# One recurrence form in place of three: h as five fp32 products and one sum on every diagonal of up to 92 cells

## The chip, the cores and the metric

One NeuronCore of a Trainium2 chip runs the whole program once. The metric is the device time of one execution in microseconds; lower is better. Engines are named as the profile names them: PE (TensorE, with its weight loads as PEld), DVE (VectorE), ACT (ScalarE), POOL (GpSimd) and SP, which only issues DMAs.

## The reference, cut to what matters

Two layers follow each other. The first is a circular 7 x 7 convolution with gates over a 4 x 128 x 128 x 128 image (stages 1 and 2 of the kernel, untouched here). The second is a two-dimensional LSTM over the 128 x 128 grid, for 4 images and 128 channels. A cell needs the state of its upper and its left neighbour:

```
f0 = sigmoid(pf0 + h_u @ uf0)
f1 = sigmoid(pf1 + h_l @ uf1)
hsum = h_u + h_l
it = sigmoid(pi + hsum @ ui)
ot = sigmoid(po + hsum @ uo)
cp = tanh(pc + hsum @ uc)
c = f0 * c_u + f1 * c_l + it * cp
h = ot * tanh(c)
```

The p terms are x times five other 128 x 128 matrices plus a bias. The result is x + h.

## The kernel before, in words

Stage 3 (`stage3`, L913 on) walks the 255 diagonals of the grid, since all cells of a diagonal are independent. Diagonal d has n cells, 1 up to 128 and back to 1. A diagonal of more than 10 cells (`MERGED`) is done as two *steps*, one for each half of the images, so a step has 2n columns; the 20 diagonals of up to 10 cells are one step of 4n columns. Together 490 steps. While one half is in PE, the other is in ACT and DVE; with a merged step there is no other half.

PE runs, in program order for each step: the bias products (L1131, five where n is at most 40, else four), 15 fp16 products of x (L1123: three for each of five gates, since x and the weights are each split into a high and a low fp16 part), and then the products of h, which wait for the diagonal before. Weights are always a 128 x 128 block, loaded anew for every product. Then ACT takes the sigmoid of f0, f1 and i at once (L1207), the tanh of the candidate (L1211 or L1214), the sigmoid of o (L1217), splits a later x (L1193) and takes tanh of the cell (L1225). DVE makes the cell (L1248, L1253, L1259, L1266), the low part of a later x (L1232), and h with what the next diagonal needs of it. Engines run their own streams in order and meet only at semaphores (`h_done`, `sums_done`, `gates_done`, `act_done`, `cell_done`).

What PE and DVE do with h depends on m, the number of cells of the next diagonal:

- m up to 10, and m above 92: *high, low and sum*. DVE writes h (L1285), its high part (L1288), its low part (L1297) and the sum of neighbours for both parts (L1312); PE does 6 fp16 products of `h_split` for f0 and f1 and 9 of `hsum` for i, c and o.
- m from 11 to 72 (`DIRECT`): *24 fp16 products*. DVE writes the high part straight from the product (L1276), h (L1285) and the low part (L1297); there is no sum, and PE does the products of both neighbours for all gates.
- m from 73 to 92 (`WHOLE`): *five fp32 products*. DVE writes h (L1285) and `h_total`, the fp32 sum of both neighbours (L1307); PE does one fp32 product each for f0 and f1 on `h_rows` (L1144), and one each for i, c and o on `h_total` (L1148). The trace has two records, each with a weight load of its own, for one fp32 product; they are called *passes* here, as an fp16 product is one pass.

`h_done` counts three for a step, and PE, ACT and POOL wait for values that `h_at` and `high_at` work out. POOL adds eight finished diagonals at a time to the output by a DMA (L1102), and from diagonal 128 on clears part of the row buffer first (L1090).

Of the kernel before, what the change touches and what calls it, by code (L numbers as in the profile page):

```python
# [30 lines left out]
ALU = mybir.AluOpType  # L31
# [21 lines left out]
DIAGS = 2 * HW - 1  # L53
# [829 lines left out]
SPLIT_SLOTS = 4  # L883
AHEAD = 3
MERGED = 10
DIRECT = 72
WHOLE = 92
NARROW = 40
GRID = 1.5 * 2.0 ** 13
# [4 lines left out]
def diagonal(d):  # L894

    return max(0, d - (HW - 1)), HW - abs(HW - 1 - d)
# [16 lines left out]
def stage3(nc, prepared, ln, x2_last, out):  # L913
# [7 lines left out]
    steps, before = lstm_steps()  # L921
    last_step_of = {d: k for k, (d, _, _) in enumerate(steps)}
    blocks = [(d0, min(ROWS, DIAGS - d0)) for d0 in range(0, DIAGS, ROWS)]
    with ExitStack() as ctx:
# [15 lines left out]
        h_split = [sb(f"h_split{s}", [P, 2, B, HW + 2], F16) for s in range(2)]  # L940
# [23 lines left out]
        h_done = sem("h_done")  # L964
# [6 lines left out]
        H_STEP, H_BOTH, H_LO = 3, 2, 3  # L971
# [23 lines left out]

        def summed(k):

            d = steps[k][0] + 1
            return d < DIAGS and not MERGED < diagonal(d)[1] <= DIRECT

        def whole(k):

            return summed(k) and DIRECT < diagonal(steps[k][0] + 1)[1] <= WHOLE

        def rounded_product(k):

            return steps[k][0] + 1 < DIAGS and not summed(k)

        def neighbours(k):

            d, b0, b1 = steps[k]
            j0, m = diagonal(d + 1)
            t = h_padded[d // ROWS % H_SLOTS]
            return [t[:, q:q + B * ROWS * HW].rearrange("p (b r i) -> p b r i", b=B, r=ROWS)[:, b0:b1, d % ROWS, j0:j0 + m]
                    for q in range(2)]

        def h_at(k):

            if whole(k):
                return H_STEP * (k + 1)  # L1020
            return H_STEP * k + (2 if rounded_product(k) else 1)

        def high_at(k):

            return H_STEP * k + (1 if rounded_product(k) else 2)

        def sums_through(k):

# [2 lines left out]
        def alternate(k):  # L1031

            return k + 1 < len(steps) and before[k + 1] is not None and before[k + 1] < k
# [81 lines left out]
        @block.tensor  # L1115
        def _(pe):
            pe.wait_ge(states_clear, 1)
            for k, (d, b0, b1) in enumerate(steps):
                i0, n = diagonal(d)
                gate_ps = {g: packed(ps[k % 2][:, q, :], k) for g, q in PS_SLOT.items()}  # L1120

                def product(g, part, w_half, rhs, start=False, stop=False):
                    return pe.matmul(gate_ps[g], w_split[:, w_half, part, GATES.index(g), :], rhs,  # L1123
                                     start=start, stop=stop, skip_group_check=True)

                if k >= 2:
                    pe.wait_ge(act_done, A_STEP * (k - 2) + A_OUT)
                by_matmul = GATES if n <= NARROW else GATES[:NSIG]
                for q, g in enumerate(by_matmul):

                    pe.matmul(columns(ps[k % 2][:, PS_SLOT[g], :], k), w_bias[0:BIAS_ROWS, q * P:(q + 1) * P],  # L1131
                              columns(ones[0:BIAS_ROWS], k), start=(g != "f1"), stop=False, skip_group_check=True)
                pe.wait_ge(x_lo_ready, k + 1)
                x_hi, x_lo = x_half(k, 0), x_half(k, 1)
                for g in PS_SLOT:
                    product(g, 0, 0, x_hi, start=(g not in by_matmul))
                    product(g, 0, 0, x_lo)
                    product(g, 0, 1, x_hi)


                if before[k] is not None and whole(before[k]):
                    pe.wait_ge(h_done, H_STEP * (before[k] + 1))
                    for g, cells in zip(("f0", "f1"), neighbours(before[k])):
                        pe.matmul(gate_ps[g], w_full[:, GATES.index(g), :], cells,  # L1144
                                  start=False, stop=True, skip_group_check=True)
                    pe.wait_ge(sums_done, sums_through(before[k]))
                    for g in ("i", "c", "o"):
                        pe.matmul(gate_ps[g], w_full[:, GATES.index(g), :], h_total[:, b0:b1, i0:i0 + n],  # L1148
                                  start=False, stop=True, skip_group_check=True).then_inc(gates_done, 1)
                    continue  # L1150

                prev = h_split[(d + 1) % 2]
                if before[k] is not None:
                    pe.wait_ge(h_done, high_at(before[k]))
                up, left = ([prev[:, half, b0:b1, i0 + q:i0 + q + n] for half in range(2)] for q in range(2))
                summing = before[k] is not None and summed(before[k])

                cells_of = {"f0": [up], "f1": [left], "i": [up, left], "o": [up, left], "c": [up, left]}
                direct = ("f0", "f1") if summing else ("f0", "f1", "i", "c", "o")
                for g in direct:  # L1160
                    for hi, _ in cells_of[g]:
                        product(g, 1, 0, hi)
                        product(g, 1, 1, hi)
                if before[k] is not None:
                    pe.wait_ge(h_done, H_STEP * before[k] + H_LO)
                for g in direct:
                    for _, lo in cells_of[g]:
                        done = product(g, 1, 0, lo, stop=(lo is cells_of[g][-1][1]))
                    if g not in ("f0", "f1"):
                        done.then_inc(gates_done, 1)  # L1170
                if summing:
                    pe.wait_ge(sums_done, sums_through(before[k]))
                    hi, lo = hsum[:, 0, b0:b1, i0:i0 + n], hsum[:, 1, b0:b1, i0:i0 + n]
                    for g in ("i", "c", "o"):
                        product(g, 1, 0, hi)
                        product(g, 1, 1, hi)
                        product(g, 1, 0, lo, stop=True).then_inc(gates_done, 1)
# [51 lines left out]
        def _(dve):  # L1229
# [39 lines left out]
            def h_and_its_high(k):  # L1269
                d, b0, b1 = steps[k]  # L1270
                i0, n = diagonal(d)
                here = slice(1 + i0, 1 + i0 + n)
                o, t = packed(gates[k % 2][:, 3], k), packed(tanh_c[k % 2], k)
                dve.wait_ge(act_done, A_STEP * k + A_TANH)
                if rounded_product(k):
                    dve.tensor_tensor(h_split[d % 2][:, 0, b0:b1, here], o, t, ALU.mult).then_inc(h_done, 1)  # L1276
                blk, row = divmod(d, ROWS)
                if row == 0 and b0 == 0:
                    if blk >= H_SLOTS:
                        dve.wait_ge(h_added[blk % H_SLOTS], 16 * (blk // H_SLOTS))  # L1280
                    else:
                        dve.wait_ge(h_cleared, blk + 1)
                    if blk >= HW // ROWS:
                        dve.wait_ge(h_cleared, H_SLOTS + blk - HW // ROWS + 1)
                dve.tensor_tensor(h_here(k), o, t, ALU.mult).then_inc(h_done, H_STEP if whole(k) else 1)  # L1285
                if d + 1 < DIAGS and not rounded_product(k) and not whole(k):
                    dve.wait_ge(h_done, h_at(k))
                    dve.tensor_scalar(h_split[d % 2][:, 0, b0:b1, here], h_here(k), GRID, GRID,  # L1288
                                      ALU.add, ALU.subtract).then_inc(h_done, 1)
# [10 lines left out]
            def h_sums(k):  # L1300

                d, b0, b1 = steps[k]
                if whole(k):
                    j0, m = diagonal(d + 1)
                    up, left = neighbours(k)
                    dve.wait_ge(h_done, H_STEP * (k + 1))
                    dve.tensor_tensor(h_total[:, b0:b1, j0:j0 + m], up, left, ALU.add).then_inc(sums_done, 1)  # L1307
                elif summed(k):
                    j0, m = diagonal(d + 1)
                    split = h_split[d % 2]  # L1310
                    dve.wait_ge(h_done, H_STEP * k + H_LO)
                    dve.tensor_tensor(hsum[:, :, b0:b1, j0:j0 + m], split[:, :, b0:b1, j0:j0 + m],  # L1312
                                      split[:, :, b0:b1, 1 + j0:1 + j0 + m], ALU.add).then_inc(sums_done, 1)

            kept_parts(0)
            for k, (d, _, _) in enumerate(steps):
# [8 lines left out]
                if k + AHEAD < len(steps):  # L1325
                    x_low(k + AHEAD)
                h_and_its_high(k)
                if rounded_product(k) and alternate(k):
                    kept_parts(k + 1)
                    h_low(k)  # L1330
                    continue
                h_low(k)

                if alternate(k) and not whole(k):
# [125 lines left out]
```

## Time and profile before

| | |
|---|---|
| median of 3 runs | 2022.56 us (2021.89 to 2024.3) |
| the profiled execution: time, span | 2022.38 us, 2020.6 us |
| PE busy / PE weight loads busy | 1838.8 us (91%) / 1405.9 us (70%) |
| DVE / ACT / POOL busy | 1666.1 (82%) / 1300.5 (64%) / 294.7 (15%) us |
| mean granted TensorE clock | 0.957 of full |

The span runs from the first to the last instruction; 1.8 us lie around it. Busy shares are means over all three stages, and a busy PE is not a PE at its peak. The row PEclk of the page, and the column PEclk of a table by stretches, give the TensorE clock that was granted: 1.00 is 2.4 GHz, 0.50 is 1.2 GHz; a number between them is a mean over a stretch that has both. Stage 3 takes the time from about 760 us to the end.

### The profile page before, as it was taken

Reading aid. Unit: us, or ns where it says so; the run is one execution under the profiler, and the core shown is the slowest. Engines: PE = TensorE matmul, PEld = TensorE weight load, DVE = VectorE, ACT = ScalarE, POOL = GpSimd, SP = SyncE. Lnnn points to the kernel's source line nnn. Section 1 sums busy time; section 2 is a strip of 40 time slices with the busy share of each in tenths; the row PEclk is TensorE's granted clock in tenths of the full one; section 3 lists DMA queues with packets and bytes.
Section 4 is the critical chain, followed back from the end, with each engine's and each line's share of the span. In section 5 each row is a group of like instructions: output and inputs, shape, how many; then the busy total and the mean of one; then the engine's idle time right before and its main releaser. Section 6 shows DMA issues by size and latency. Waiting matters only on the chain.

```text
span 2020.6 us, 50237 instructions
## 1 busy us (share of the span) xinstructions
PE 1838.8 (91%) x20185; PEld 1405.9 (70%) x20185; DVE 1666.1 (82%) x4904; ACT 1300.5 (64%) x2930; POOL 294.7 (15%) x386
## 2 busy tenths in 40 slices
PE   6999999998778865899999999999999999999984
PEld 2444444443323325899999989988899899999873
DVE  4899988886787775788887899999999987888874
ACT  2777676767314434777777767776666677777763
POOL 3344343442111111000000000000000000000000
PEclk9999999999899985899999999999999999999995
DMA  7677878664889978666434333333432344335445
GB/s 306 261 286 273 312 284 309 270 249 159 299 317 383 393 280 241 114 121 115 93 75 86 86 78 72 84 82 79 76 63 57 65 78 80 62 63 105 73 86 109
DMA packets 220091, 334.73 MB, mean 166 GB/s; under 512 B 134352, under 2 KB 171600, under 8 KB 215248
## 3 DMA queue, kind: packets, MB, share of 16 engines
q1 hardware_dynamic: 196048, 239.49, 35.5%
q0 software_dynamic: 16896, 66.85, 18.1%
q10 hardware_dynamic: 6912, 25.17, 3.1%
q8 instruction: 158, 2.59, 0.5%
q14 instruction: 77, 0.63, 0.1%
HBM read 188.68 MB, written 133.96 MB: 160 GB/s over the span
## 4 chain that ended last, share of the span: by engine, by line
PE 27%; DVE 26%; ACT 6%; issue 3%; POOL 0%; DMA 0%; SPq 0%; DVEq 0%; ACTq 0%
PE gates_ps L1123 19%; DVE ring L1248 5%; ACT tanh_c L1225 4%; DVE cell L1266 4%; DVE h_rows L1285 3%; PE gates_ps L1148 3%; DVE h_split L1297 3%; DVE kept_sum L1253 3%; DVE new L1259 3%; PE gates_ps L1131 3%; PE gates_ps L1144 2%; DVE h_split L1288 2%; DVE hsum L1312 2%; DVE h_split L1276 1%; ACT ring L1207 1%
## 5 line engine op out<-in xcount | busy, mean ns | idle before, releaser
L1123 PE MATMUL gates_ps<-x_split,gate_w_split 128*128 128x26 f16 (+48 forms) x7350 | 525.0, 222 | 12.8 <-issue 10.0
L1123 PEld LDWEIGHTS gates_ps<-x_split,gate_w_split 128*128 128x128 f16 x7350 | 457.7, 98 | 19.2 <-issue 10.6
L1123 PE MATMUL gates_ps<-h_split,gate_w_split 128*128 128x22 f16 (+44 forms) x6942 | 399.0, 208 | 42.6 <-DVE h_split L1288 23.1
L1123 PEld LDWEIGHTS gates_ps<-h_split,gate_w_split 128*128 128x128 f16 x6942 | 340.3, 98 | 60.4 <-DVE h_split L1288 25.0
L323 PE MATMUL conv_ps<-x_in,ring 128*128 128x512 f32 x768 | 343.4, 600 | 6.3 <-POOL x_in L302 6.2
L1225 ACT ACTIVATE tanh_c<-cell 128x36 f32<-128x36 f32 (+31 forms) x490 | 154.9, 316 | 287.3 <-DVE cell L1266 286.9
L1207 ACT ACTIVATE ring<-gates_ps,ps_scale 128x108 f32<-128x108 f32 (+31 forms) x490 | 286.6, 585 | 76.4 <-PE gates_ps L1123 49.0
L1248 DVE TENSOR_TENSOR ring<-ring,cell 128x72 f32<-128x72 f32 (+31 forms) x490 | 213.3, 435 | 65.4 <-ACT ring L1207 61.8
L323 PEld LDWEIGHTS conv_ps<-x_in,ring 128*128 128x128 f32 x768 | 142.0, 190 | 172.5 <-issue 163.2
L359 ACT ACTIVATE gate<-conv_ps 64x1024 f32<-64x1024 f32 x128 | 130.3, 1018 | 169.1 <-PE conv_ps L323 167.9
L1102 POOL DMA_DIRECT2D out<-h_rows x32 | 38.9, 1215 | 1196.1 <-DVE h_rows L1285 895.4
L1131 PE MATMUL gates_ps<-ones,gate_w_bias 65*128 65x28 bf16 (+62 forms) x2100 | 201.5, 219 | 5.3 <-DVE ones L1236 5.3
L428 DVE TENSOR_TENSOR prod<-conv_ps,gate 64x1024 f32<-64x1024 f32 x128 | 156.1, 1220 | 52.2 <-ACT gate L359 49.8
L1285 DVE TENSOR_TENSOR h_rows<-ring,tanh_c 128x36 f32<-128x36 f32 (+31 forms) x490 | 144.8, 296 | 55.7 <-ACT tanh_c L1225 46.2
L1217 ACT ACTIVATE ring<-gates_ps,ps_scale 128x36 f32<-128x36 f32 (+31 forms) x490 | 182.1, 372 | 0.0
L1214 ACT ACTIVATE cand<-gates_ps,gate_bias,ps_scale 128x82 f32<-128x82 f32 (+29 forms) x350 | 169.4, 484 | 0.0
L1123 PE MATMUL gates_ps<-hsum,gate_w_split 128*128 128x186 f16 (+42 forms) x1449 | 153.9, 250 | 7.1 <-DVE hsum L1312 1.9
L1266 DVE TENSOR_TENSOR cell<-kept_sum,new 128x36 f32<-128x36 f32 (+31 forms) x490 | 146.2, 298 | 16.8
L1131 PEld LDWEIGHTS gates_ps<-ones,gate_w_bias 65*128 65x128 bf16 x2100 | 142.0, 98 | 10.4 <-DVE ones L1236 5.4
L1123 PEld LDWEIGHTS gates_ps<-hsum,gate_w_split 128*128 128x128 f16 x1449 | 114.2, 98 | 42.4 <-DVE hsum L1312 37.2
L1253 DVE TENSOR_TENSOR kept_sum<-ring 128x36 f32<-128x36 f32 (+31 forms) x490 | 142.2, 290 | 0.7
L1259 DVE TENSOR_TENSOR new<-ring,cand 128x36 f32<-128x36 f32 (+31 forms) x490 | 142.2, 290 | 0.0
(135 smaller groups left out, 2541.3 us busy)
## 6 DMA issues: line engine op xcount, KB each, us to landing
out<-h_rows POOLq DMA_DIRECT2D x31, 2048.0 KB, 14.1
x_in<-x_tiles SPq DMA_DIRECT2D x24, 2312.0 KB, 9.0
conv_scratch<-soft SPq DMA_DIRECT2D x32, 1024.0 KB, 5.1
x_slot<-x_res SPq DMA_DIRECT2D x48, 512.0 KB, 7.7
ring<-conv_scratch SPq DMA_DIRECT2D x48, 512.0 KB, 6.2
x_slot<-x_tiles SPq DMA_DIRECT2D x8, 2312.0 KB, 9.0
ring<-toeplitz SPq DMA_DIRECT2D x32, 512.0 KB, 3.6
out<-skewed ACTq DMA_DIRECT2D x32, 512.0 KB, 7.2
```

The costliest lines, as they stand in the source:

```text
L323: mm = pe.matmul(conv_ps[m % CONV_RING][:, bb * TILES:(bb + 2) * TILES], toep[g % TOEP_SLOTS][:, c, right, :], rhs, start=(right == 0), st ...
L1123: return pe.matmul(gate_ps[g], w_split[:, w_half, part, GATES.index(g), :], rhs, start=start, stop=stop, skip_group_check=True)
L1131: pe.matmul(columns(ps[k % 2][:, PS_SLOT[g], :], k), w_bias[0:BIAS_ROWS, q * P:(q + 1) * P], columns(ones[0:BIAS_ROWS], k), start=(g != "f ...
L1207: act.activation(gates[s][:, 0:3, 0:cols], ps[s][:, 0:3, 0:cols], ACT.Sigmoid, scale=ps_scale[:, 0:1]).then_inc(act_done, 1)
L1214: act.activation(columns(cand[s], k), columns(ps[s][:, PS_SLOT["c"], :], k), ACT.Tanh, bias=bias[:, NSIG:NSIG + 1], scale=ps_scale[:, 0:1] ...
L1217: act.activation(columns(gates[s][:, 3], k), columns(ps[s][:, PS_SLOT["o"], :], k), ACT.Sigmoid, scale=ps_scale[:, 0:1]).then_inc(act_done, 1)
L1225: act.activation(packed(tanh_c[s], k), cell[d % 2][:, b0:b1, 1 + i0:1 + i0 + n], ACT.Tanh).then_inc(act_done, 1)
L1248: dve.tensor_tensor(packed(kept[k % 2], k), packed(gates[k % 2][:, 0:2], k), up_left, ALU.mult).then_inc(cell_done, 1)
L1253: dve.tensor_tensor(columns(kept_sum[k % 2], k), columns(kept[k % 2][:, 0], k), columns(kept[k % 2][:, 1], k), ALU.add).then_inc(cell_done, 1)
L1259: dve.tensor_tensor(columns(new[k % 2], k), columns(gates[k % 2][:, 2], k), columns(cand[k % 2], k), ALU.mult).then_inc(cell_done, 1)
L1266: dve.tensor_tensor(cell[d % 2][:, b0:b1, 1 + i0:1 + i0 + n], packed(kept_sum[k % 2], k), packed(new[k % 2], k), ALU.add).then_inc(cell_do ...
L1285: dve.tensor_tensor(h_here(k), o, t, ALU.mult).then_inc(h_done, H_STEP if whole(k) else 1)
```

## The change

`DIRECT` and the form with 24 fp16 products go. `whole` now holds for every next diagonal of 1 to 92 cells, so that the five fp32 products with the one fp32 sum also take the place of high, low and sum where m is at most 10. Above 92 cells nothing changes. `neighbours` is called with the diagonal and the images instead of a step, which for merged steps lets PE read its own images' columns.

```diff
-DIRECT = 72
 WHOLE = 92
...
         def summed(k):
-            d = steps[k][0] + 1
-            return d < DIAGS and not MERGED < diagonal(d)[1] <= DIRECT
+            return steps[k][0] + 1 < DIAGS
         def whole(k):
-            return summed(k) and DIRECT < diagonal(steps[k][0] + 1)[1] <= WHOLE
-
-        def rounded_product(k):
-
-            return steps[k][0] + 1 < DIAGS and not summed(k)
+            return summed(k) and diagonal(steps[k][0] + 1)[1] <= WHOLE
...
             if whole(k):
                 return H_STEP * (k + 1)
-            return H_STEP * k + (2 if rounded_product(k) else 1)
+            return H_STEP * k + 1
...
-                    for g, cells in zip(("f0", "f1"), neighbours(before[k])):
+                    for g, cells in zip(("f0", "f1"), neighbours(d - 1, b0, b1)):
...
-                if rounded_product(k):
-                    dve.tensor_tensor(h_split[d % 2][:, 0, b0:b1, here], o, t, ALU.mult).then_inc(h_done, 1)
...
-                if d + 1 < DIAGS and not rounded_product(k) and not whole(k):
+                if d + 1 < DIAGS and not whole(k):
...
-                if rounded_product(k) and alternate(k):
-                    kept_parts(k + 1)
-                    h_low(k)
-                    continue
                 h_low(k)
```

What it does to PE is seen first in the merged steps. These are rows of PE's stream at the steps of 12 and 16 columns (`h_split`, `hsum`: the fp16 parts and their sum; `h_rows`, `h_total`: fp32 h and its sum). Before:

```order
L1131 MATMUL gates_ps<-ones,gate_w_bias 128x12 x5
L1123 MATMUL gates_ps<-x_split,gate_w_split 128x12 x15
L1123 MATMUL gates_ps<-h_split,gate_w_split 128x12 x6
L1123 MATMUL gates_ps<-hsum,gate_w_split 128x12 x9
L1131 MATMUL gates_ps<-ones,gate_w_bias 128x16 x5
```

And of the change, at the same place:

```order
L1116 MATMUL gates_ps<-x_split,gate_w_split 128x12 x15
L1137 MATMUL gates_ps<-h_rows,gate_w_full 128x12 x2
L1141 MATMUL gates_ps<-h_total,gate_w_full 128x12 x3
L1124 MATMUL gates_ps<-ones,gate_w_bias 128x16 x5
L1116 MATMUL gates_ps<-x_split,gate_w_split 128x16 x15
```

Fifteen fp16 passes became five fp32 products (ten passes) at the same place; in steps of 22 to 144 columns it is 24 fp16 passes that become ten. DVE's stream at a step of 86 columns, with what each row waits for, before:

```order
L1276 TENSOR_TENSOR h_split<-ring,tanh_c 128x2x43 [waits act_done]
L1285 TENSOR_TENSOR h_rows<-ring,tanh_c 128x2x43
L1248 TENSOR_TENSOR ring<-ring,cell 128x2x88 [waits act_done]
L1297 TENSOR_TENSOR h_split<-h_rows,h_split 128x2x43 [waits h_done]
L1259 TENSOR_TENSOR new<-ring,cand 128x86 [waits act_done]
L1253 TENSOR_TENSOR kept_sum<-ring 128x86 [waits cell_done]
```

And of the change:

```order
L1276 TENSOR_TENSOR h_rows<-ring,tanh_c 128x2x43 [waits act_done]
L1298 TENSOR_TENSOR h_total<-h_rows 128x2x44 [waits h_done]
L1241 TENSOR_TENSOR ring<-ring,cell 128x2x88 [waits act_done]
L1252 TENSOR_TENSOR new<-ring,cand 128x88 [waits act_done]
L1246 TENSOR_TENSOR kept_sum<-ring 128x88 [waits cell_done]
```

The high and the low part are gone, and the sum stands ahead of the other half's first product instead; DVE has one instruction fewer for each such step.

## Rows read from the trace of the kernel before

**Rows 1.** The page: granted clock in 40 slices, and the costliest group of h products.

```profile
PEclk9999999999899985899999999999999999999995
...
L1123 PE MATMUL gates_ps<-h_split,gate_w_split 128*128 128x22 f16 (+44 forms) x6942 | 399.0, 208 | 42.6 <-DVE h_split L1288 23.1
```

**Rows 2.** Stretches, first sigmoids (L1207) alone: length, ACT busy (count), PEclk, DMA.

```profile
764.90:788.70 23.80, 2.88 (x9) 0.50 0.95 328
788.70:899.90 111.20, 25.30 (x66) 0.87 0.68 126
899.90:930.40 30.50, 7.75 (x16) 1.00 0.59 116
930.40:1029.70 99.30, 23.91 (x42) 1.00 0.47 92
1740.30:1839.20 98.90, 23.87 (x42) 1.00 0.47 85
1839.30:1948.90 109.60, 26.23 (x62) 1.00 0.53 87
1949.00:1981.30 32.30, 6.45 (x20) 0.74 0.45 84
1981.35:2005.50 24.15, 3.12 (x10) 0.50 0.49 89
```

**Rows 3.** Timeline of PE at 98 columns, full clock: start, duration, what, count.

```profile
916.53 0.83 PE L1123 MATMUL gates_ps<-x_split,gate_w_split 128*128 128x98 f16 x15
917.20 1.23 PE L1123 MATMUL gates_ps<-h_split,gate_w_split 128*128 128x98 f16 x24
918.27 0.34 PE L1131 MATMUL gates_ps<-ones,gate_w_bias 65*128 65x98 bf16 x4
```

**Rows 4.** Waits from 788.7 to 899.9: in total, times, longest.

```profile
PE gates_ps L1123 <- issue: 12.1, 8, 2.9
ACT ring L1207 <- PE gates_ps L1123: 12.0, 8, 2.8
```

**Rows 5.** Timeline of PE at 146 columns, full clock, the fp32 form.

```profile
1028.74 0.71 PE L1144 MATMUL gates_ps<-h_rows,gate_w_full 128*128 128x146 f32 x4
1029.28 0.91 PE L1148 MATMUL gates_ps<-h_total,gate_w_full 128*128 128x146 f32 x6
1030.03 0.42 PE L1131 MATMUL gates_ps<-ones,gate_w_bias 65*128 65x146 bf16 x4
```

**Rows 6.** Timeline of PE: small fp32 products outside stage 3.

```profile
331.50 0.38 PE L330 MATMUL mean_ps<-skewed_last,all_ones 128*128 128x128 f32 x2
...
430.04 0.38 PE L314 MATMUL ssq_ps<-ssq,all_ones 128*128 128x4 f32 x2
...
751.12 0.59 PE L741 MATMUL small_ps<-mv,avg 128*128 128x4 f32 x2 [3.56 <-DVEq L866]
```

**Rows 7.** Stretches, all engines: busy us (count) of PE, PEld, DVE, ACT, POOL; PEclk.

```profile
764.90:807.60 42.70, 26.77 (x821) 24.49 (x818) 24.38 (x165) 21.58 (x108) 1.45 (x1) 0.50 0.87 245
807.70:817.80 10.10, 8.65 (x301) 7.88 (x297) 7.94 (x58) 7.52 (x38) 1.23 (x1) 1.00 0.88 153
1968.30:2020.60 52.30, 22.25 (x623) 19.61 (x619) 22.50 (x147) 17.18 (x87) 3.13 (x3) 0.50 0.60 112
```

**Rows 8.** Timeline of PE at 22 columns, low clock.

```profile
787.91 0.82 PE L1123 MATMUL gates_ps<-h_split,gate_w_split 128*128 128x22 f16 x24 [1.15 <-DVE h_split L1276]
788.57 0.29 PE L1131 MATMUL gates_ps<-ones,gate_w_bias 65*128 65x22 bf16 x5
```

**Rows 9.** Timeline of a merged step's turn, low clock: h, the sum, the next sigmoid.

```profile
1980.10 0.18 DVE L1285 TENSOR_TENSOR h_rows<-ring,tanh_c 128x22 f32<-128x22 f32 x1 [0.19 <-ACT tanh_c L1225]
1980.75 0.18 DVE L1312 TENSOR_TENSOR hsum<-h_split 128x40 f16<-128x40 f16 x1
...
1981.37 0.36 ACT L1207 ACTIVATE ring<-gates_ps,ps_scale 128x120 f32<-128x120 f32 x1 [1.30 <-PE gates_ps L1123]
```

**Rows 10.** Waits from 1839 to 1982.

```profile
PE gates_ps L1123 <- issue: 6.5, 5, 2.2
DVE h_rows L1285 <- POOL h_rows L1090: 4.8, 5, 1.4
```

More of the change, by code:

```diff
@@ L996, in summed, with neighbours @@
         def summed(k):
-            d = steps[k][0] + 1
-            return d < DIAGS and not MERGED < diagonal(d)[1] <= DIRECT
+            return steps[k][0] + 1 < DIAGS
         def whole(k):
-            return summed(k) and DIRECT < diagonal(steps[k][0] + 1)[1] <= WHOLE
-        def rounded_product(k):
-            return steps[k][0] + 1 < DIAGS and not summed(k)
-        def neighbours(k):
-            d, b0, b1 = steps[k]
+            return summed(k) and diagonal(steps[k][0] + 1)[1] <= WHOLE
+        def neighbours(d, b0, b1):
             j0, m = diagonal(d + 1)
@@ L1020, in h_at @@
                 return H_STEP * (k + 1)
-            return H_STEP * k + (2 if rounded_product(k) else 1)
+            return H_STEP * k + 1
         def high_at(k):
-            return H_STEP * k + (1 if rounded_product(k) else 2)
+            return H_STEP * k + 2
         def sums_through(k):
@@ L1304, in h_sums @@
                     j0, m = diagonal(d + 1)
-                    up, left = neighbours(k)
+                    up, left = neighbours(d, b0, b1)
                     dve.wait_ge(h_done, H_STEP * (k + 1))
```

## The prediction, as made before the change was run

> **What bounds the kernel now.** I read the page first. Its clock row is at 9 in nearly every slice, with one 5 about the start of stage 3 and one in the last slice [rows 1]; those two places will matter. The change touches the steps whose next diagonal has at most 92 cells, and among them not those of 73 to 92 (146 to 184 columns), which have the new form already. So I cut stage 3 into stretches by the number of columns and counted first sigmoids in each, which gives the time of a half-diagonal [rows 2]. Way up: 10 merged steps; 66 steps of 22 to 86 columns in 111.2 us, 1.69 us each; 16 of 88 to 102 in 30.5, 1.90 each; 42 of 104 to 144 in 99.3, 2.37 each. Way down: 42 in 98.9; 62 steps of 102 to 42 columns in 109.6; 20 of 40 to 22 in 32.3; 10 merged. A merged step takes 2.4 to 2.8 us.
>
> Which engine sets these? At 98 columns 24 products of h run from 917.20 to 918.27, so 44.6 ns a pass, and 15 of x from 916.53 to 917.20, 44.7 [rows 3]: 43 passes make 1.92 us, all of the period. Above some 90 columns PE alone is the bound, at a pass of columns/2.4 + some 3 ns. Below that it isn't quite: at 22 columns a pass takes 27 ns (24 from 787.91 to 788.57 [rows 8]), 44 of them 1.19 us, and in the narrow steps PE has holes put down to "issue", 12.1 us in 8 on the way up and 6.5 in 5 on the way down, each up to 2.9 us, during which ACT waits for PE [rows 4, 10]. PE's own stream ran dry there.
>
> **What an fp32 pass costs.** This decides everything. At 146 columns six passes take 1029.28 to 1030.03, 125 ns each: twice the columns of one fp16 pass, 146/1.2 = 122 ns, and some 3 more. The four passes before took 0.54 us where 0.50 would be the pace; the extra 45 ns is the first fp32 weight load, of which one fp16 pass of 63 ns hid the rest [rows 5]. So a full fp32 load takes about 108 ns at the full clock. It agrees with the small products: a pair of passes with 4 columns takes 0.38 us, as long as a pair with 128, which is 107 ns of streaming [rows 6]. Below 128 columns an fp32 pass therefore doesn't get cheaper; I take 107 ns, bounds 105 and 113.
>
> At the low clock the pair with 4 columns takes 0.59 [rows 6], 0.21 more for two loads. If all of it is load, a load is 107 + 103 = 210 ns; a doubling would be 213. I take 213. If it is shared evenly by loads and by the passes behind them, a load is about 160, the lower bound. The fp16 pass at the low clock is columns/1.2, never under 27 ns [rows 8].
>
> The Trainium skill, "TensorE: Matmul & The Clock Gate", section on LDWEIGHTS, has a load at its columns divided by 1.2 GHz, 107 ns for 128, and says that fast weight loads are not for FP32. The full-clock rows agree with that. Taken literally it would be 107 ns at the low clock too, against the 0.21 us more in the pair; the low-clock terms below would then shrink from 127.8 us to 32.
>
> **Steps at the full clock.** A new step costs 20 passes of bias and x (19 above 80 columns), the load that isn't hidden, and ten fp32 passes. At 60 columns: 20 x 27.7 + 80 + 10 x 107 = 1.70 us; at 22: 0.50 + 0.08 + 1.07 = 1.66; at 86: 1.87. Compared with what the stretches take now that is next to nothing: 1.79 against 1.77 us for the 62 steps down, +1.6 us; +0.5 us for the 16 steps of 88 to 102 columns. PE's stream has 30 passes for a step rather than 44, so I expect it to run dry no more, which is in this comparison. From 104 to 144 columns ten passes of 107 to 122 ns replace 24 of 46 to 63: at 124 columns 19 x 54.4 + 53 + 1070 = 2.16 us. The 42 steps up sum to 92.2 us against 99.3, the 42 down to 92.2 against 98.9: -7.1 and -6.7. DVE, with seven instructions instead of eight, needs no more than it does now, and h and its sum come ahead of the passes that need them.
>
> **The clock.** Before, it is 0.50 from 764.9 to 807.6, through all merged steps, comes up only once steps of 28 and 30 columns had followed each other without a hole, falls again, and is 0.50 from 1968.3 to the end [rows 7]. In that first stretch PE was busy 26.77 of 42.7 us. What the new narrow step feeds the array is less than any of these neighbours: a pass of 22 to 60 columns, with the array waiting for weights in the rest of each load. And at the low clock the loads double too, so the state holds itself: a step of 60 columns costs 20 x 51.5 + 160 + 2130 = 3.32 us in place of 1.61. I forecast that the clock stays low through most of the way up. Where it rises no row says, so I have to choose: after 86 columns (a step 3.66 us, now 1.86), and on the way down I let it fall at 40. Each 2 columns more or less on the way up are two steps of 1.8 us, so 3.6 us; 2 columns on the way down 2.6.
>
> The 66 steps up then sum to 213.4 us (mean 3.23) against 111.2: +102.2. The 20 steps down sum to 58.0 (2.90) against 32.4: +25.6.
>
> **Merged steps, low clock.** Before: from h at 1980.10 over three more DVE instructions (the last, the sum, ends 1980.93) to the sigmoid at 1981.37, 1.27 us [rows 9]. After: h ends at 0.18, the four passes for f0, f1 and the two for i follow at 213 ns, the last starts at 0.2 + 1.28 = 1.5, and with 0.25 for its way through the array and the semaphore the sigmoid begins at 1.75 to 1.8. So +0.5 us each, 20 steps, +10.
>
> Sum: 102.2 + 0.5 - 7.1 - 6.7 + 1.6 + 25.6 + 10 = +126 us on the profiled execution's 2022.38, which is within 0.2 us of the median: **2148 us**.
>
> **Rivals.**
> *The clock stays up* (0.14). PE never idles in the new narrow steps, since it loads weights all the time, and if that keeps the clock granted, only the full-clock terms count: 66 steps up +2.2, 20 down +0.7, the rest -11.7 as above, and merged steps 0.15 us shorter, since six passes of 107 take the place of three DVE instructions: -3. Together -12, **2010.6 us**, faster. It is this one if the clock is 1.00 at 22 to 60 columns. Against it: the merged steps before also load weights in 26.77 busy us [rows 7] and stay low. The Trainium skill, same page, Part 1, says that the monitor goes by how busy PE has been and advises to keep PE continuously busy; read that way it is this rival's rule, since weight loading is work.
> *An early rise* (0.12). Loads count in part, or cost 160 ns at the low clock: the rise comes near 60 columns and the fall near 30 to 40. Then the way up costs some +55 rather than +102 and the total is about +75, **2097 us**.
> *The load isn't slower at the low clock* (0.05). The 0.21 us more in the pair is the passes' way through the array alone [rows 6]. Low-clock steps are then 1.68 us at 22 columns and 2.88 at 86: +32 in place of +127.8, merged steps unchanged, **2043 us**. This is what the Trainium skill's page above gives if read literally.
> *No floor* (0.02). fp32 loads hide under earlier passes after all; narrow steps fall to DVE's pace, 7/8 of now, some -30 us, **1992 us**. The pairs of rows 6 speak against it.
>
> **How the numbers follow.** The forecast has 0.67; its own range is 2120 to 2180 (rise between 78 and 96 columns, the fall as early as 46 if a wait for POOL [rows 10] makes a hole there, load 200 to 215 ns). The early rise adds 0.12 down to about 2070. So the range is 2070 to 2180 and leaves out the rest. Faster by over 0.2% (4 us, about what a measurement of this kernel can tell from no change): 0.16, the first and last rival. Within 0.2%: 0.02, if the clock stays up and the wide steps gain less than I say. Slower: 0.82.
>
> **What the profile of the changed kernel would show.** The page's clock row with 5 in three or four slices at the start of stage 3 and at its end; L1137 and L1141 in passes 213 ns apart at 22 to 80 columns on the way up, 107 apart on the way down above 40; first sigmoids 3.0 to 3.7 us apart on the way up, 1.7 to 1.9 at the same widths on the way down; 2.2 us at 124 columns; PE "issue" holes nearly gone; merged steps 0.5 us longer. Wrong if the clock rises at 22 to 40 columns, or if passes at the low clock are not near 213 ns apart.

## The result: 6% slower, and where the time is

The changed kernel takes 2146.95 us (median of 4 runs, 2139.92 to 2153.48), the kernel before 2023.43 us in its runs beside them. The ratio is 1.060 with a 95% interval of 1.057 to 1.063. The profiled execution took 2143.41 us with a span of 2141.6 us, 121.0 us more than the span of before, at a mean granted clock of 0.906 instead of 0.957.

The page of the changed kernel shows in which slices. PEclk is the granted clock in tenths over 40 slices; the two groups under it are the fp16 products of x and the fp32 products on the sum.

```profile
span 2141.6 us, 43081 instructions
...
PEclk9999999998999855556999999999999999999965
...
L1116 PE MATMUL gates_ps<-x_split,gate_w_split 128*128 128x26 f16 (+48 forms) x7350 | 541.9, 227 | 2.9 <-DVE x_split L1225 2.9
...
L1141 PE MATMUL gates_ps<-h_total,gate_w_full 128*128 128x28 f32 (+46 forms) x2082 | 369.2, 320 | 0.0
```

Where [rows 1] had one 5 about the start of stage 3, four slices are now at 5. A table of three stretches gives the edges and what PE did in them (length, then busy us and count of PE, PEld, DVE, ACT, POOL, the clock, DMA):

```profile
764.00:1003.50 239.50, 233.29 (x2272) 232.27 (x2269) 106.22 (x533) 110.54 (x404) 6.28 (x5) 0.50 0.44 97
1003.70:2048.00 1044.30, 1036.66 (x11948) 988.58 (x11946) 897.31 (x2985) 767.67 (x2026) 38.89 (x38) 1.00 0.42 79
2048.20:2126.00 77.80, 73.67 (x803) 72.67 (x800) 33.33 (x187) 33.22 (x137) 3.87 (x4) 0.50 0.31 55
```

The clock is 1.2 GHz from the start of stage 3 to 1003.5, when steps of 88 columns run, and again from 2048.2, at 38 columns. In the first of these stretches PE is busy 233 of 239.5 us, and its weight loading 232. In the narrow steps of that stretch, 22 to 86 columns, neither ever rests:

```profile
798.10:1002.75 204.65, 204.65 (x1975) 204.65 (x1975) 93.83 (x462) 96.91 (x347) 4.83 (x4) 0.50 0.34 64
```

The first sigmoids, cut into the same stretches as in [rows 2] (length, ACT busy and count, clock, DMA):

```profile
798.10:1002.75 204.65, 26.15 (x66) 0.50 0.34 64
1002.80:1034.80 32.00, 7.97 (x16) 0.99 0.50 98
1034.90:1128.60 93.70, 23.96 (x42) 1.00 0.48 95
1839.00:1932.10 93.10, 23.83 (x42) 1.00 0.52 91
1932.20:2044.40 112.20, 27.12 (x62) 1.00 0.52 83
2044.50:2096.70 52.20, 6.77 (x20) 0.53 0.29 54
2096.80:2126.30 29.50, 2.89 (x10) 0.50 0.40 72
```

Set against those rows, in us. Each stretch is counted here from its first sigmoid to the first one of the next stretch, so some numbers differ by 0.1 from the lengths of the rows:

| steps | before | after | measured | forecast |
|---|---|---|---|---|
| merged, up and down | 50.0 | 63.8 | +13.8 | +10 |
| 22 to 86 columns, up | 111.2 | 204.7 | +93.5 | +102.2 |
| 88 to 102, up | 30.5 | 32.0 | +1.5 | +0.5 |
| 104 to 144, up | 99.4 | 93.8 | -5.6 | -7.1 |
| 144 to 104, down | 98.9 | 93.2 | -5.7 | -6.7 |
| 102 to 42, down | 109.7 | 112.3 | +2.6 | +1.6 |
| 40 to 22, down | 32.4 | 52.3 | +19.9 | +25.6 |

The sum is +120.0; stage 3 starts 1.2 us later in this execution, and the steps above 144 columns make up the remaining -0.2.

The same width at both levels of the clock is the clearest reading. PE at 60 columns on the way up, and at 60 and 58 on the way down:

```profile
904.67 0.46 PE L1124 MATMUL gates_ps<-ones,gate_w_bias 65*128 65x60 bf16 x5
904.95 0.94 PE L1116 MATMUL gates_ps<-x_split,gate_w_split 128*128 128x60 f16 x15
905.69 1.09 PE L1137 MATMUL gates_ps<-h_rows,gate_w_full 128*128 128x60 f32 x4
906.58 1.49 PE L1141 MATMUL gates_ps<-h_total,gate_w_full 128*128 128x60 f32 x6
907.86 0.46 PE L1124 MATMUL gates_ps<-ones,gate_w_bias 65*128 65x60 bf16 x5
...
2011.76 0.64 PE L1137 MATMUL gates_ps<-h_rows,gate_w_full 128*128 128x60 f32 x4
2012.23 0.83 PE L1141 MATMUL gates_ps<-h_total,gate_w_full 128*128 128x60 f32 x6
2012.90 0.30 PE L1124 MATMUL gates_ps<-ones,gate_w_bias 65*128 65x58 bf16 x5
2013.03 0.58 PE L1116 MATMUL gates_ps<-x_split,gate_w_split 128*128 128x58 f16 x15
2013.45 0.63 PE L1137 MATMUL gates_ps<-h_rows,gate_w_full 128*128 128x58 f32 x4
```

A step takes 904.67 to 907.86, 3.19 us, at the low clock and 2011.76 to 2013.45, 1.69 us, at the full one. Six passes with what follows take 906.58 to 907.86, 213 ns each, and 2012.23 to 2012.90, 111 to 112 ns each. By the pace of [rows 5], where a pass streams twice the columns of an fp16 one, 120 columns' worth would take 100 and 50 ns: the passes wait for their weights at either level.

### The profile page after: what moved, and what is told of

Read it like the earlier page. It is cut to its first block, busy times and chain, and to the rows that moved or that the text cites. A ratio compares the mean times of both kernels' runs of the same rounds, so it can differ in the third digit from the quotient of the medians.

```text
span 2141.6 us, 43081 instructions
## 1 busy us (share of the span) xinstructions
PE 2004.1 (94%) x16618; PEld 1584.1 (74%) x16618; DVE 1658.7 (77%) x4617; ACT 1331.7 (62%) x2930; POOL 294.6 (14%) x386
## 3 DMA queue, kind: packets, MB, share of 16 engines
q8 instruction: 130, 2.13, 0.4%
## 4 chain that ended last, share of the span: by engine, by line
PE 40%; DVE 20%; ACT 3%; issue 1%; DMA 0%; SPq 0%; POOL 0%; DVEq 0%; ACTq 0%
PE gates_ps L1141 14%; PE gates_ps L1116 12%; PE gates_ps L1137 10%; DVE ring L1241 4%; PE gates_ps L1124 3%; DVE h_rows L1276 3%; ACT tanh_c L1218 3%; DVE cell L1259 3%; DVE h_split L1288 3%; DVE kept_sum L1246 2%; DVE hsum L1303 2%; DVE new L1252 2%; DVE h_split L1279 2%; ACT ring L1210 0%; ACT ring L1200 0%
## 5 line engine op out<-in xcount | busy, mean ns | idle before, releaser
L1116 PE MATMUL gates_ps<-x_split,gate_w_split 128*128 128x26 f16 (+48 forms) x7350 | 541.9, 227 | 2.9 <-DVE x_split L1225 2.9
L1116 PEld LDWEIGHTS gates_ps<-x_split,gate_w_split 128*128 128x128 f16 x7350 | 474.6, 102 | 8.6 <-DVE x_split L1225 3.0
L1141 PE MATMUL gates_ps<-h_total,gate_w_full 128*128 128x28 f32 (+46 forms) x2082 | 369.2, 320 | 0.0
L1141 PEld LDWEIGHTS gates_ps<-h_total,gate_w_full 128*128 128x128 f32 x2082 | 339.0, 233 | 0.0
L1137 PE MATMUL gates_ps<-h_rows,gate_w_full 128*128 128x28 f32 (+46 forms) x1388 | 278.4, 329 | 10.9 <-DVE h_rows L1276 10.9
L1137 PEld LDWEIGHTS gates_ps<-h_rows,gate_w_full 128*128 128x128 f32 x1388 | 229.9, 231 | 13.3 <-DVE h_rows L1276 13.1
L1124 PE MATMUL gates_ps<-ones,gate_w_bias 65*128 65x28 bf16 (+62 forms) x2100 | 210.4, 226 | 5.3 <-DVE ones L1229 5.3
L1124 PEld LDWEIGHTS gates_ps<-ones,gate_w_bias 65*128 65x128 bf16 x2100 | 177.9, 113 | 11.2 <-DVE ones L1229 5.4
L1207 ACT ACTIVATE cand<-gates_ps,gate_bias,ps_scale 128x82 f32<-128x82 f32 (+29 forms) x350 | 169.4, 484 | 0.0
L1116 PE MATMUL gates_ps<-hsum,gate_w_split 128*128 128x186 f16 (+35 forms) x1278 | 145.8, 259 | 7.1 <-DVE hsum L1303 2.1
```

What stands on the lines that cost most here:

```text
L1137: pe.matmul(gate_ps[g], w_full[:, GATES.index(g), :], cells, start=False, stop=True, skip_group_check=True)
```

## The experiments

Six kernels tell four things apart: whether the clock or the form is slow, what lifts the clock, what the merged steps cost by themselves, and which part of the change gains. Each is set against runs of the kernel before on the same chip: 2023.16 us for the bursts of products, the merged steps alone and the form from 52 cells on, 2023.73 us for the burst of weight loads and the form from 28 cells on.

**A burst of products before the steps of 44 columns.** The changed kernel, with one burst in PE's stream:

```diff
+                if d == 21 and b0 == 0:
+                    for _ in range(34):
+                        pe.matmul(ps[k % 2][:, 3, :], ones[:, 0:P], ones[:], start=True, stop=True,
+                                  skip_group_check=True)
```

> The changed kernel with 34 extra bf16 products of 256 columns (ones by ones, into a PSUM slot that nobody reads) in one row, once, on the way up just before the first step of 44 columns; nothing else is touched. The clock theory: the narrow fp32 steps are slow because the clock is low, and it is low because nothing lifts it; on the way down the same widths ran at the full clock from 102 to 40 columns. So the burst lifts the clock to 1.00, it stays there, and the 44 steps of 44 to 86 columns take 1.7 us each instead of 3.2. That is some 66 us less, for a burst of about 7 us: 2147 - 59 = 2088 us, between 2080 and 2100. The rival, that fp32 steps of these widths are slow or pull the clock down whatever came before: the clock is back at 0.50 within a few us, the steps stay at 3.2 us, and the burst is simply added, 2154 us.

Measured: 2087.01 us (2085.91 to 2088.1), ratio to before 1.031 (1.0295 to 1.0325), so 60 us less than the changed kernel for 34 extra products. PE at the burst and behind it:

```profile
854.78 5.86 PE L1123 MATMUL gates_ps<-ones 128*128 128x256 bf16 x34
860.48 0.29 PE L1128 MATMUL gates_ps<-ones,gate_w_bias 65*128 65x44 bf16 x5
860.61 0.53 PE L1116 MATMUL gates_ps<-x_split,gate_w_split 128*128 128x44 f16 x15
860.98 0.62 PE L1141 MATMUL gates_ps<-h_rows,gate_w_full 128*128 128x44 f32 x4
861.43 0.84 PE L1145 MATMUL gates_ps<-h_total,gate_w_full 128*128 128x44 f32 x6
862.10 0.30 PE L1128 MATMUL gates_ps<-ones,gate_w_bias 65*128 65x44 bf16 x5
```

Tables of stretches of this kernel, all engines, before and after the clock rose:

```profile
750.40:858.70 108.30, 92.73 (x997) 90.36 (x998) 44.74 (x239) 46.49 (x180) 10.88 (x6) 0.50 0.56 136
859.00:1975.00 1116.00, 1108.44 (x13151) 1060.26 (x13149) 951.20 (x3256) 821.06 (x2229) 42.48 (x41) 1.00 0.42 81
```

And first sigmoids alone, the 44 steps of 44 to 86 columns on the way up:

```profile
861.90:939.20 77.30, 18.64 (x44) 1.00 0.61 114
```

The changed kernel takes for the same 44 steps:

```profile
858.60:1002.75 144.15, 18.65 (x44) 0.50 0.34 64
```

The first step behind the burst takes 1.62 us (860.48 to 862.10), and the clock stays at 1.00 for 1116 us. The same instructions on the same widths take 77.3 us or 144.2, by what level of the clock they begin at. So the form isn't slow; the state it runs in is, and it keeps itself at either level. Of the 67 us gained some 6 go to the burst, and on the way down the clock fell earlier here, at 1975.0, which costs about 7 us more; 1.5 us of the 57.5 between the two profiled executions lie ahead of stage 3.

**The same burst before the steps of 22 columns** (`d == 10` in the edit above).

> The same burst of 34 products, once, but just before the first step of 22 columns. The clock theory: on the way down the clock fell at 38 columns by itself, so at 22 the burst lifts it and it falls again within a few steps; then everything is as in the changed kernel, low until 88 columns: 2147 + 7 less a few us, 2145 to 2155. The rival, that a lifted clock stays up because PE is never idle, whatever the width: all 66 steps at 1.7 us, about 2147 - 97 + 7 = 2057 us.

Measured: 2141.75 us (one run). All engines, as before:

```profile
750.40:798.00 47.60, 31.70 (x334) 29.60 (x335) 17.45 (x86) 16.66 (x66) 9.65 (x5) 0.50 0.86 230
798.20:804.80 6.60, 6.60 (x109) 6.41 (x106) 2.10 (x14) 2.40 (x12) 0.00 (x0) 1.00 0.68 135
805.00:999.40 194.40, 194.40 (x1880) 194.40 (x1879) 89.62 (x441) 92.21 (x331) 4.83 (x4) 0.50 0.33 62
```

The burst lifts the clock at 798.1 and it is gone 6.8 us later, although PE is busy 194.40 of the next 194.40 us. The first 1.9 of the 6.8 us are still the burst, the others three steps of 22, 22 and 24 columns. At these widths the full clock isn't kept; at 44 columns it is. A single run of 2141.75 lies inside the changed kernel's own spread, so the run shows the clock and not a gain.

**A burst of weight loads.** The changed kernel once more, at the place of the first burst:

```diff
+                if d == 21 and b0 == 0:
+                    for _ in range(17):
+                        pe.matmul(ps[k % 2][:, 3, 0:4], w_full[:, 0, :], w_full[:, 0, 0:4], start=True, stop=True,
+                                  skip_group_check=True)
```

> The changed kernel with 17 extra fp32 products of 4 columns, once, at the place of the burst that lifted the clock (before the first step of 44 columns): 34 passes, each bound by its 213 ns weight load, so PE is as busy and for as long as in that burst, 7.2 us, but with next to no columns. If weight loading doesn't hold the clock up, it stays at 0.50, the steps stay at 3 us and more, and the run is the changed kernel with 7 us added: 2147 to 2160 us. The rival, that the clock goes by PE being busy with whatever it does: it rises as after the other burst, 2088 us.

Measured: 2146.9 us (one run), the changed kernel's time. PE at the burst, and then a table of the burst and of the stretch from 865.1 to 1002.8:

```profile
855.58 7.39 PE L1123 MATMUL gates_ps<-gate_w_full 128*128 128x4 f32 x34
862.84 0.35 PE L1128 MATMUL gates_ps<-ones,gate_w_bias 65*128 65x44 bf16 x5
```

```profile
855.60:862.80 7.20, 7.20 (x35) 7.20 (x36) 1.21 (x7) 0.75 (x4) 0.00 (x0) 0.50 0.00 1
865.10:1002.80 137.70, 137.70 (x1260) 137.70 (x1261) 62.10 (x295) 63.66 (x221) 3.60 (x3) 0.50 0.36 67
```

The 34 passes take 855.58 to 862.84, 213.5 ns each, with 4 columns in each: that is the load by itself. PE was busy throughout, longer than in the first burst, and the clock did not rise. The rival that PE's being busy with loads holds the clock up falls with this run and with the long stretches at 0.50 above. The two bursts have 34 passes each and differ in columns, 256 and 4, but also in type and data; these were not told apart. The 7.3 us of the burst are not all to be seen in one total, since the changed kernel's runs differ by 13.6 us among themselves.

**The merged steps alone.** The kernel before, with the fp32 form in the merged steps only:

```diff
-            return summed(k) and DIRECT < diagonal(steps[k][0] + 1)[1] <= WHOLE
+            m = diagonal(steps[k][0] + 1)[1]
+            return summed(k) and (m <= MERGED or DIRECT < m <= WHOLE)
...
```

Left out are the lines that call `neighbours` with the diagonal and the images, as the changed kernel does.

> The kernel before, with the fp32 form added in the 20 merged steps (up to 10 cells) alone; 11 to 92 cells are as before. Theory: ten loads of 213 ns at the low clock outweigh the three DVE instructions saved, +0.7 us a step as in the changed kernel, 2023.4 + 14 = 2037 us (2032 to 2042), with the clock coming up where it did before. The rival, that merged steps gain by the shorter DVE chain and were slow in the changed kernel for another reason: 2020 us.

Measured: 2038.96 us (2036.71 to 2040.73), ratio 1.0072 (1.0057 to 1.0087): +15.8 us by the medians. The table above has 13.8 us for this part of the change, which lies inside the interval (11.5 to 17.6 us), and in this run's profile the merged steps take 63.0 us against 50.0, with the fp16 form in the narrow steps kept. In its page's clock row only one slice about the start of stage 3 is at 5, as in [rows 1].

**The fp32 form from 28 cells on.** The kernel before with one number changed:

```diff
-DIRECT = 72
+DIRECT = 27
```

> The kernel before with its lower bound of the fp32 form moved from 73 to 28 cells (steps of 56 to 182 columns). The steps of 56 to 86 columns have the same fp32 form as in the changed kernel, where they took 3.1 to 3.6 us on the way up, but here narrow fp16 steps come ahead of them and the clock is up when they begin. Clock theory: 1.7 to 1.87 us a step both ways; -11 us from 104 columns on, +2 each way for 56 to 102: 2023.2 - 7 = 2016 us (2010 to 2024). The rival, that the form is slow at these widths on the way up whatever the clock: 32 steps at +1.5 us, 2064 us.

Measured: 2015.75 us (2013.13 to 2016.84), ratio 0.9961 (0.9946 to 0.9975). First sigmoids of its 32 steps of 56 to 86 columns on the way up:

```profile
844.10:901.60 57.50, 14.04 (x32) 1.00 0.63 119
```

and of the changed kernel's:

```profile
894.70:1002.80 108.10, 14.04 (x32) 0.50 0.31 58
```

1.80 us a step against 3.38. PE runs the same products in them; here they begin at the full clock, which the narrow fp16 steps ahead of them had reached. No extra product was needed for it.

**The fp32 form from 52 cells on**, `DIRECT = 51` in the same line.

> The kernel before with its lower bound of the fp32 form moved from 73 to 52 cells, so that steps of 104 to 182 columns have it; everything narrower is as before. Theory: this is the part of the change that gains, ten fp32 passes of 111 to 122 ns for 24 fp16 passes of 46 to 63, at the full clock: -5.6 us up and -5.7 down as in the changed kernel, 2023.4 - 11.3 = 2012 us (2009 to 2015). The rival, that the gain seen there was a by-product of what came before it: no change, 2023.

Measured: 2014.33 us (2010.77 to 2015.8), ratio 0.9950 (0.9936 to 0.9964), 8.8 us less than before and faster than both kernels. First sigmoids of the two stretches of 104 to 144 columns:

```profile
930.00:1023.40 93.40, 23.91 (x42) 1.00 0.48 97
1733.50:1826.70 93.20, 23.92 (x42) 1.00 0.50 91
```

They took 99.4 and 98.9 before [rows 2]: -6.0 and -5.7, as in the changed kernel. The forecast was 2012; the profiled execution took 2012.32, and the median is 2 us above it. The way down from 102 columns, which the edit leaves alone, took 111.9 us in that execution against 109.7, with the clock at 0.97 over that stretch instead of 1.00, so a scatter of 2 us is no surprise. Whether the bound is 28 or 52 makes no difference that these runs can tell.

## Why the prediction was right, and where its terms were off

The forecast was 2148 us, the measurement 2146.95, and +126 against +123.5 by the medians, +121.0 between the profiled executions. The mechanism was right, but such closeness is luck in part. By the table the two terms of the narrow steps (up from 22 to 86 columns, down from 40) were 14.4 us too high together and all others 8.3 too low, and the place of the rise, worth 3.6 us for each width, was chosen without a row for it. By its own steps:

- *What bounds the steps.* Confirmed. In the narrow stretch up PE is busy 204.65 of 204.65 us (the row above), and the holes put down to "issue" in [rows 4, 10] are gone: the group L1116 above has 2.9 us of idle time, none of it "issue".
- *The fp32 pass is bound by its load.* Confirmed. The low-clock load is 213 ns as chosen (213.5 in the burst of loads). The full-clock pass is 111 ns, 4 more than the 107 taken, inside its bounds; it is a part of the wide steps' smaller gain, -11.3 us instead of -13.8.
- *The step's sum.* One term was mis-sized, the rest of the first fp32 load, which isn't hidden behind the fp16 pass ahead. At the low clock I charged 160 ns for it at 60 columns, and by the same sum (213 less an fp16 pass of 27) 186 at 22, on top of ten loads of 213. The rows of a step of 22 columns on the way up:

```profile
798.73 0.30 PE L1124 MATMUL gates_ps<-ones,gate_w_bias 65*128 65x22 bf16 x5
798.88 0.55 PE L1116 MATMUL gates_ps<-x_split,gate_w_split 128*128 128x22 f16 x15
799.27 1.03 PE L1137 MATMUL gates_ps<-h_rows,gate_w_full 128*128 128x22 f32 x4
800.13 1.45 PE L1141 MATMUL gates_ps<-h_total,gate_w_full 128*128 128x22 f32 x6
801.41 0.30 PE L1124 MATMUL gates_ps<-ones,gate_w_bias 65*128 65x24 bf16 x5
```

  From the first fp32 pass to the next bias product it is 2.14 us here and 2.17 at 60 columns (905.69 to 907.86), and ten passes of 213 ns are 2.13. So 0.01 and 0.04 us are left for the rest of the first load, and it grows with the width where my sum lets it shrink. The step of 22 columns takes 2.68 us where the sum gives 2.86, and the 66 steps up took 3.10 us each instead of 3.23, +93.5 instead of +102.2. Why so little of the first load shows was not found; the reading of the 45 ns in [rows 5], on which I built the term, doesn't carry over to these widths. At the full clock the same error met its opposite: 80 + 1070 ns at 60 columns is 1.15 us, the rows have 1.14 (2011.76 to 2012.90), but as ten passes of 111 to 112 with 0.02 beside them.
- *The clock.* Low through the narrow steps on the way up and full at the same widths on the way down, as forecast; the first burst and the form from 28 cells on show that it is what makes their time. Where it rises and falls was a choice, after 86 and at 40; it was at 88 and at 38, and that near was luck. The clock of 0.53 over the stretch from 40 columns down means 3.5 us at the full clock, two steps, which is part of why it cost 19.9 us and not 25.6.
- *Merged steps.* Mis-sized the other way: 0.7 us each instead of 0.5. The way that I added up, from h to the next first sigmoid, went from 1.27 to 1.81 us in the mean of 16 merged steps, +0.54 as forecast. The way from there back to h, which I took as unchanged, went from 1.37 to 1.55: the sigmoid of o waits for the last passes and starts 0.80 us after the first sigmoid instead of 0.37. In the step of 8 columns below it is 0.85 (766.81 and 767.66, with an idle ACT of 0.16 us ahead), and ACT's normalising of x stands behind it, so that tanh is late too, 1.51 us after the first sigmoid where it was 1.00 before:

```profile
766.81 0.28 ACT L1200 ACTIVATE ring<-gates_ps,ps_scale 128x24 f32<-128x24 f32 x1 [1.80 <-PE gates_ps L1141]
767.66 0.27 ACT L1210 ACTIVATE ring<-gates_ps,ps_scale 128x8 f32<-128x8 f32 x1 [0.16 <-PE gates_ps L1141]
767.92 0.50 ACT L1181 ACTIVATE xhat<-xhat,ln 128x128 f32<-128x128 f32 x1
768.32 0.20 ACT L1218 ACTIVATE tanh_c<-cell 128x8 f32<-128x8 f32 x1
```

- *The rivals.* That the clock stays up since PE is never idle fell with the burst of loads and with the 204.65 busy us at 0.50. The Trainium skill, "TensorE: Matmul & The Clock Gate", Part 1, has the monitor go by how busy PE has been; read as counting loads, that doesn't hold here. (The advice to keep PE busy stands in that page of the Trainium skill under "Why this matters for your kernels".) That the load isn't slower at the low clock fell too, since a pass bound by its load takes 213 ns there and 111 at the full one. The same page of the Trainium skill, section "LDWEIGHTS", gives columns divided by 1.2, 107 ns for 128: the full clock is within 4 ns of it, the low clock at twice that. (What it says of fast weight loads and FP32 stands in its section on weight-path perf modes.) An early rise didn't come. The three closing chances don't follow from the rivals: the forecast, the early rise and the rival of the load are 0.84 for slower, and with the 0.02 for no change taken from the rival of the clock that stays up, 0.14 are left for faster.

What stays open: the exact width at which the level changes in a given run. It was 88 and 38 columns in the changed kernel's profile, but the fall came at 1975.0 us, at steps of about 44 columns, in the first burst's, and the changed kernel's runs are 13.6 us apart, before's 2.5 in the same comparison. That this scatter is the place of the rise or fall was not shown. Open too is why the first fp32 load of a step shows so little.

## What to carry to other kernels

Count loads as well as columns: 24 fp16 products became 5 fp32 ones, but these are ten passes, and an fp32 pass never took less than its weight load, 111 ns at 2.4 GHz and 213 ns at 1.2. Ten of them cost 1.1 or 2.1 us however narrow the step; at the full clock that gained time from 104 columns on, where 24 fp16 passes cost more. Where a form thins out what the array streams, price it at both levels of the clock and ask which level its stretch begins at; the same 44 steps took 77 or 144 us by that alone. And an edit that gains in one range and loses in another should be bounded by range: from 52 cells on the new form saves 9 us, over all ranges it loses 124.

## What the runs showed of the hardware that wasn't expected

A busy PE doesn't tell the clock: 194.40 of 194.40 us busy at 0.50, and 1108 of 1116 at 1.00, in stretches that both have the steps of 44 to 86 columns. The forecast rested on this, and the runs showed how far it goes. The level was carried by history: 34 products of 256 columns, 5.7 us in all, brought the 44 steps behind them from 144 to 77 us where these were 44 columns wide and more; where they were 22 wide the full clock was gone after 6.8 us. Not expected was the cost of changing from fp16 to fp32 passes: 0.01 to 0.04 us at the low clock at 22 and 60 columns beyond ten passes of 213 ns, where a load of 213 less one fp16 pass had been charged.
